# Half-width value sums, maximum rows copied by ScalarE and split by GpSimd, unread matmuls at both ends of an attention loop, and four PSUM banks for the experts' first products

### Which function is being tuned?

```python
# attention of layer 1: 16 heads of 8 features, 2048 tokens, no mask
attn = softmax(einsum('bhqd,bhkd->bhqk', q, k) * 8 ** -0.5)
out  = einsum('bhqk,bhkd->bhqd', attn, v)
# experts of layer 1: the two best of 8 experts per token, computed for all 8 and gated
score = relu(xf @ rw1 + rb1) @ rw2 + rb2
for e in range(8):
    h = relu(xf @ W1[e] + b1[e])          # 128 -> 512
    out = out + gate[:, e:e + 1] * (h @ W2[e] + b2[e])
```

### Which lines change?

1. `values` issues each value sum in two halves of 256 queries: the first where the whole stood, the second after score 3.
2. Of `minus_max` only the reduction stays on VectorE (`maximum`); GpSimd does the rest (`split_max`, three instructions). The copy of the rows goes to ScalarE, before the exponentials of step 14 of a group, and `max_rows` to the end of step 13 instead of 12. The copy of `U` goes from the middle of step 1 to the start of step 2.
3. Matmuls whose results nobody reads are issued before the loop (`keep_busy`, 128x512 on all rows, 46 in all) and, in steps 236 to 255, at the two places of the `nat` (`keep_warm`, two matmuls each on row groups 2 and 3).
4. The experts' and the router's first products use banks 0, 1, 4 and 5 in turn (`up_bank`) instead of two.

The waits on banks are rewritten to fit (`reads`, `wait_turn`).

```diff
@@ -221,7 +221,7 @@
         score_bank = [(4, 5, 7)[n % 3] for n in range(255)] + [5]
-        turn_kt, rows_kt = 2, 12
+        turn_kt, rows_kt = 2, 13
         turns = [("nat", k, pair) for k in range(17) for pair in range(2)] + [("rows", 0)] \
@@ -242,15 +242,28 @@
         def score(n):
             return bank((4, 5, 7)[n % 3])
+        def up_bank(fb):
+            return bank((0, 1, 4, 5)[fb])
         def turn_bank(*what):
             at = turn_at[what]
             return 2 * (at % 2) if at <= last_nat else at % 2
-        def turn_free(*what):
+        reads = [sum(t[0] != "rows" for t in turns[:i + 1]) for i in range(len(turns))]
+        def turn_read(*what):
+            return reads[turn_at[what]]
+        def wait_turn(engine, *what):
             at = turn_at[what]
-            return at - 1 if at <= last_nat else at
+            behind = at - 2 if at <= last_nat else at - 1
+            if behind >= 0:
+                engine.wait_ge(sem.bank_read, reads[behind])
+                if turns[behind][0] == "rows":
+                    engine.wait_ge(sem.rows_read, turns[behind][1] + 1)
         stacks = [(0, 0, tb) for tb in range(TB)] + [(1, 0, 0)] + [(0, 1, tb) for tb in range(TB)] \
             + [(1, hg, 0) for hg in range(1, HG)] + [(0, hg, tb) for hg in range(2, HG) for tb in range(TB)] \
@@ -317,13 +330,28 @@
                     pool.wait_ge(sem.st_ready, 64 * (4 * (qb - 1) + hg + 1))
                 pool.tensor_copy(Qb[:, hg, :], Qs[:, hg, cols(qb, 512)]).then_inc(sem.q_filled, 1)
+            def split_max(grp):
+                at = 3 * grp
+                pool.wait_ge(sem.m_top, grp + 1)
+                if grp:
+                    pool.wait_ge(sem.bank_ready, turn_at["rows", grp - 1] + 1)
+                mn4 = mn[:, :].rearrange("p (q g) -> p q g", g=G4)
+                pool.tensor_scalar(mhi[:, :], mn[:, :], -1.0, None, ALU.mult).then_inc(sem.m_step, 1)
+                pool.tensor_scalar(m2[:, :, 0:4], mn4, -1.0, None, ALU.mult).then_inc(sem.m_step, 1)
+                pool.wait_ge(sem.m_step, at + 2)
+                pool.tensor_tensor(m2[:, :, 4:8], m2[:, :, 0:4], mhi[:, :].bitcast(F32).rearrange("p (q g) -> p q g", g=G4),
+                                   ALU.subtract).then_inc(sem.m_step, 1)
             for hg in range(1, HG):
                 pool.wait_ge(sem.kq_done, stacks.index((1, hg, 0)) + 1)
                 fill(0, hg)
+            split_max(0)
             pool.wait_ge(sem.kq_done, len(stacks))
-            with pool.Fori(1, TB) as qb:
-                for hg in range(HG):
-                    fill(qb, hg)
+            for grp in range(1, 16):
+                split_max(grp)
+                if grp <= 12:
+                    fill((grp - 1) // 4 + 1, (grp - 1) % 4)
         @block_.scalar
@@ -477,9 +505,18 @@
                     act.activation(Qb[:, 0, :], Qs[:, 0, 0:512].bitcast(F32), ACT.Copy).then_inc(sem.first_filled, 1)
+            def copy_max_rows(grp):
+                act.wait_ge(sem.bank_ready, turn_at["rows", grp] + 1)
+                if due(grp):
+                    act.wait_ge(sem.mrow_in, 32 * grp)
+                act.activation(mT[:, :], ps[0:8, turn_bank("rows", grp), :], ACT.Copy).then_inc(sem.rows_read, 1)
             def exps(s):
+                if s % 16 == (rows_kt + 1) % 16 and 0 < s < 240:
+                    copy_max_rows(s // 16 + 1)
                 for g in range(G4):
-                    if s % 16 == 1 and g == 2 and s > 16:
+                    if s % 16 == 2 and g == 0 and s > 16:
                         act.wait_ge(sem.pv_ready, 16 * (s // 16))
                         act.activation(U[:, :], bank(6), ACT.Copy).then_inc(sem.u_copied, 1)
@@ -491,6 +528,7 @@
                     act.activation(probs[:, 4 * (s % 4) + g, :], score(n), ACT.Exp, scale=SCALE1) \
                        .then_inc(sem.exp_done, 1)
+            copy_max_rows(0)
             for s in range(256):
                 exps(s)
             act.wait_ge(sem.pv_ready, 256)
@@ -527,14 +565,14 @@
             def moe(tb):
                 for fb in range(FB):
                     act.wait_ge(sem.rh_ready, 4 * tb + fb + 1)
-                    act.activation(rh[:, fb, :], bank(4 + fb % 2), ACT.Relu, bias=mw["rb1"][:, fb:fb + 1]) \
+                    act.activation(rh[:, fb, :], up_bank(fb), ACT.Relu, bias=mw["rb1"][:, fb:fb + 1]) \
                        .then_inc(sem.rh_copied, 1)
                 def hidden(e):
                     for fb in range(FB):
                         act.wait_ge(sem.eh_ready, 32 * tb + 4 * e + fb + 1)
                         col = e * FB + fb
-                        act.activation(eh[:, e % 2, fb, :], bank(fb % 2), ACT.Relu,
+                        act.activation(eh[:, e % 2, fb, :], up_bank(fb), ACT.Relu,
                                        bias=mw["eb1"][:, col:col + 1]).then_inc(sem.eh_copied, 1)
                 act.wait_ge(sem.sc_ready, tb + 1)
@@ -780,23 +817,39 @@
             def turn_outputs(grp):
                 pe.wait_ge(sem.u_copied, grp)
-                pe.wait_ge(sem.bank_read, turn_free("turn", grp))
+                wait_turn(pe, "turn", grp)
                 for qt in range(4):
                     last = pe.transpose(ps[:, turn_bank("turn", grp), qt * P:qt * P + P], U[:, qt * P:qt * P + P], ident)
                 last.then_inc(sem.bank_ready, 1)
-            def values(s):
+            def values(s, half):
                 hg, kt = s // 16 % 4, s % 16
-                if kt == 0:
+                if kt == 0 and half == 0:
                     if due(s // 16):
                         pe.wait_ge(sem.u_copied, s // 16)
+                queries = slice(256 * half, 256 * half + 256)
                 for g in range(G4):
-                    pe.wait_ge(sem.exp_done, 4 * s + g + 1)
+                    if half == 0:
+                        pe.wait_ge(sem.exp_done, 4 * s + g + 1)
                     col = (4 * hg + g) * VW
-                    last = pe.matmul(ps[32 * g:32 * g + VW, 6, :], V[:, kt, col:col + VW],
-                                     probs[:, 4 * (s % 4) + g, :], start=(kt == 0), stop=(kt == 15))
-                last.then_inc(sem.pv_ready, 1)
+                    last = pe.matmul(ps[32 * g:32 * g + VW, 6, queries], V[:, kt, col:col + VW],
+                                     probs[:, 4 * (s % 4) + g, queries], start=(kt == 0 and half == 0),
+                                     stop=(kt == 15 and half == 1), skip_group_check=True)
+                if half:
+                    last.then_inc(sem.pv_ready, 1)
+            def keep_busy(count):
+                for i in range(count):
+                    last = pe.matmul(bank(4 + i % 2), Ks[:, 0, 0:P], Ks[:, 0, 0:512], start=True, stop=True)
+                return last
+            def keep_warm():
+                for g in (2, 3):
+                    rows = slice(32 * g, 32 * g + 32)
+                    pe.matmul(bank(g), Ks[rows, 0, 0:P], Ks[rows, 0, 0:512], start=True, stop=True)
             def step(s):
                 hg, kt = s // 16 % 4, s % 16
@@ -814,13 +867,21 @@
                 scores(0)
                 if 0 < s <= 256 - LEAD:
                     nat(s - 1 + LEAD, 1)
+                elif s > 0:
+                    if s == 256 - LEAD + 1:
+                        pe.wait_ge(sem.bank_read, reads[last_nat])
+                    keep_warm()
                 scores(1)
                 if s > 1:
-                    values(s - 2)
+                    values(s - 2, 0)
                 scores(2)
                 if s < 256 - LEAD:
                     nat(s + LEAD, 0)
+                elif s > 256 - LEAD:
+                    keep_warm()
                 scores(3)
+                if s > 1:
+                    values(s - 2, 1)
                 if kt == turn_kt and s > 16:
                     turn_outputs(s // 16)
                 if kt == rows_kt and s < 240:
@@ -837,22 +898,31 @@
                         stack(n)
                     for u in some_values:
                         value_tiles(u)
+            pe.wait_ge(sem.v_copied, NT // 2 - 2)
+            keep_busy(8)
             pe.wait_ge(sem.v_copied, NT // 2)
             for k in range(16, LEAD):
                 for pair in range(2):
                     nat(k, pair)
+                    if k > 16:
+                        keep_busy(3)
                 if k == 16:
+                    keep_busy(8)
                     max_rows(0)
+                    keep_busy(4)
+            keep_busy(2).then_inc(sem.busy_done, 1)
+            pe.wait_ge(sem.busy_done, 1)
             pe.wait_ge(sem.u_zero, 1)
             for s in range(256):
                 step(s)
-            values(254)
-            values(255)
+            for s in (254, 255):
+                for half in range(2):
+                    values(s, half)
             turn_outputs(16)
             def turn_heads(b):
-                pe.wait_ge(sem.bank_read, len(turns))
+                pe.wait_ge(sem.bank_read, reads[-1])
```

(38 more changed lines are left out.)

20 lines of the change are left out of this document (9 added, 11 removed).

### What does the profiler show before the change?

How to read it: one execution, slowest core, us unless ns; L and a number is a source line. 1 busy time by engine, 2 the same in 40 slices (tenths; PEclk the granted TensorE clock), 3 DMA queues, 4 the chain that set the end, 5 groups by cost and what they waited for, 6 DMA issues and landing times.

```text
span 1351.5 us, 17475 instructions
## 1 busy us (share of the span) xinstructions
PE 1167.3 (86%) x6846; PEld 604.4 (45%) x6846; DVE 875.6 (65%) x1244; ACT 794.4 (59%) x1423; POOL 18.0 (1%) x25
## 2 busy tenths in 40 slices
PE   4765999887888888888888888888888789999998
PEld 4533788523333333333323233323321258787877
DVE  4767333489799999999999999999920332212222
ACT  2435434342477777777777777777775553344342
POOL 0001000000000000000000000000000000000000
PEclk9896999889599999999999999999985889999999
DMA  9000000000000000000000000000000000000000
GB/s 364 1 0 0 1 0 0 1 0 0 1 2 1 1 2 1 1 1 1 2 1 2 1 1 1 1 2 1 1 1 1 0 0 1 9 1 8 0 8 8
DMA packets 5414, 14.56 MB, mean 11 GB/s; under 512 B 352, under 2 KB 4576, under 8 KB 4832
## 3 DMA queue, kind: packets, MB, share of 16 engines
q1 hardware_dynamic: 5056, 10.84, 2.1%
q10 hardware_dynamic: 288, 2.76, 0.5%
HBM read 12.29 MB, written 1.05 MB: 10 GB/s over the span
## 4 chain that ended last, share of the span: by engine, by line
PE 67%; DVE 17%; ACT 13%; issue 2%; DMA 1%; SPq 0%; DVEq 0%; ACTq 0%
PE ps L797 18%; PE ps L811 15%; DVE mx L1194 9%; ACT probs L491 9%; PE ps L914 9%; PE ps L677 5%; PE ps L679 4%; PE ps L678 4%; ACT eh L537 2%; PE ps L768 2%; PE ps L714 1%; PE ps L895 1%; PE ps L743 1%; DMA x<-x_in 1%; DVE Qs L1182 1%
## 5 line engine op out<-in xcount | busy, mean ns | idle before, releaser
L491 ACT ACTIVATE probs<-ps 128x512 f32<-128x512 f32 x1024 | 533.4, 601 | 193.2 <-PE ps L811 193.1
L1194 DVE TENSOR_REDUCE mx<-ps 128x2 f32<-128x1024 f32 x512 | 605.5, 1220 | 56.1 <-PE ps L768 55.5
L811 PE MATMUL ps<-Qb,Ks 32*128 32x512 f32 x1024 | 329.0, 494 | 71.5 <-ACT probs L491 71.5
L811 PEld LDWEIGHTS ps<-Qb,Ks 32*128 32x128 f32 x1024 | 127.5, 189 | 382.5 <-ACT probs L491 356.1
L797 PE MATMUL ps<-probs,V 128*16 128x512 f32 x2048 | 284.3, 629 | 0.0
L768 PE MATMUL ps<-Ks,Qb 32*128 32x512 f32 x1024 | 238.9, 506 | 17.7 <-DVE mx L1194 12.6
L537 ACT ACTIVATE eh<-ps,MW 128x512 f32<-128x512 f32 x128 | 88.0, 688 | 95.3 <-PE ps L679 94.5
L768 PEld LDWEIGHTS ps<-Ks,Qb 32*128 32x128 f32 x1024 | 96.2, 186 | 77.2 <-DVE mx L1194 44.8
L1331 DVE SCALAR_TENSOR_TENSOR acc<-ps,gate,acc 128x128 f32<-128x128 f32 x128 | 36.0, 344 | 129.3 <-PE ps L914 128.9
L914 PEld LDWEIGHTS ps<-MW,eh 128*128 128x128 f32 x1024 | 118.3, 192 | 2.6
L914 PE MATMUL ps<-MW,eh 128*128 128x128 f32 x1024 | 119.2, 275 | 0.0
(11 more groups left out here) (214 smaller groups left out, 1014.0 us busy)
## 6 DMA issues: line engine op xcount, KB each, us to landing
MW<-moe_in SPq DMA_DIRECT2D x1, 4454.0 KB, 24.3
FW<-ffn_in SPq DMA_DIRECT2D x1, 2824.5 KB, 12.4
SW<-spectral_in ACTq DMA_DIRECT2D x1, 1479.5 KB, 9.6
DW<-mods_in ACTq DMA_DIRECT2D x1, 1219.0 KB, 6.2
x<-x_in SPq DMA_DIRECT2D x4, 256.0 KB, 10.8
out<-x SPq DMA_DIRECT2D x4, 256.0 KB, 2.3
AW<-attn_in SPq DMA_DIRECT2D x1, 836.5 KB, 14.0
Qb<-mT SPq DMA_DIRECT2D x32, 8.0 KB
```

Source lines behind the costliest of these rows:

```text
L491: act.activation(probs[:, 4 * (s % 4) + g, :], score(n), ACT.Exp, scale=SCALE1) \
L811: pe.matmul(score(n), Ks[rows, hg, kt * P:kt * P + P], Qb[rows, hg, :], start=True, stop=True).then_inc(sem.st_ready, 1)
L1194: dve.tensor_reduce(mx[:, k // 16 % 2, k % 16 // 4, k % 4, 2 * pair:2 * pair + 2], ps[:, at:at + 2, :], AX, ALU.max).then_inc(sem.bank_rea ...
```

### What were the times without the change?

| | before |
|---|---|
| median of 3 runs (lowest, highest) | 1359.95 (1357.17, 1360.05) |
| the profiled execution: time, span | 1353.36, 1351.5 |
| mean granted TensorE clock | 0.945 |
| busy: PE | 1167.3 (86%) |
| busy: DVE | 875.6 (65%) |
| busy: ACT | 794.4 (59%) |
| busy: POOL | 18.0 (1%) |

### Faster or slower?

The edit saved 8.8% of the run time.

The changed kernel takes 1240.55 us (median; 1238.01 to 1243.09) against 1360.0 of the kernel before in the same comparison: ratio 0.9121 [0.9088, 0.9154], 119 us less. The profiled execution took 1238.01 us, its span is 1236.2. The forecast was 1252 us, with 1238 to 1300 as the range.

What follows compares the result with a forecast made beforehand. The prediction saw the kernel bound by a 2.59 us ScalarE-TensorE loop, with VectorE binding next at 2.25. From 1353.36, head +3, attention -76, tail -20 and experts -12 gave 1248, plus 4 for the median: 1252 us, range 1238 to 1300.

Steps and rivals of the forecast that it cites:

- no slip, tail at 2.42, no offset: Whole kernel: the forecast's low end, 1238 us, with no slips, tail steps of 2.42 us and nothing added for the median.
- the clock of 1.0 from 336 us on: TensorE's granted clock: a sign of being right, full clock from 336 us through the tail.
- 0.43 + 0.61 + 0.49 + 0.55 + 0.09 = 2.17 us: Attention step through ScalarE and TensorE: score, exponential, next score, half value sum, hand-over; 2.59 us before.
- (a): Attention loop: TensorE's instruction supply binds, 48 loads and matmuls making a step 2.68 us, 1340 in the end; chance 0.10.
- (b): Attention loop: a half value sum costs 0.70 us, filling and draining not shrinking; 1280 us in the end; chance 0.15.
- (d): Attention loop: a half value sum costs as much as a whole, step 2.82 us, 1381 in the end; chance 0.04.
- 555.8: Steps 0 to 235: VectorE's summed work in us (maxima, `maximum`, `normalise`, stands behind the rows), before start and slips.
- The copy moved off VectorE is therefore no gain: Row copy, once a group: VectorE would stand 0.66 us while ScalarE copies, against 0.67 for its own copy.
- 0.43 + 0.55 + (0.43 + 2 x 0.23 to 0.33) + 0.55: Tail step after step 235: scores, two half value sums and two queueing places, 2.42 to 2.62 us.
- the price of a place: Tail: cost of one matmul queueing behind another on the same row group, 0.23 to 0.33 us.
- (c): Tail: the clock falls despite the unread matmuls, tail 95 us, 1293 in the end; chance 0.08.
- At half clock the 46 would cost 9 us more: Head: extra cost of the 46 unread matmuls before the loop if the clock were half; 3 us later forecast.

Runs made afterwards that it cites:

- e12: Changed kernel with both half value sums placed together between scores 1 and 2, none behind score 3; 1333.03 us, ratio 0.9821 to the kernel before.
- e1: Changed kernel with each value sum whole again, where it stood before the change; 1343.31 us, ratio 0.9875 to the kernel before.
- e14: Changed kernel with one more VectorE memset of 128 x 128 numbers in each of steps 0 to 235; 1258.34 us, ratio 0.927.
- e5: Changed kernel without the unread matmuls at the end of the attention loop (steps 236 to 255); 1241.55 us, ratio 0.9067.
- e3: Changed kernel with the copy of the maximum rows on VectorE again; 1242.3 us, ratio 0.9131.
- e4: Changed kernel with the three small split instructions on VectorE again; 1250.64 us, ratio 0.9197.
- e2: Kernel before with only the halved value sums and the later U copy they need; 1268.11 us, ratio 0.9332.
- e13: Changed kernel without any unread matmuls, before the loop or at its end; 1236.67 us, ratio 0.9091.
- e6: Changed kernel without the unread matmuls ahead of the loop; 1237.27 us, ratio 0.9055.

### Why was the prediction right?

The mechanism was right, and it carries most of the gain. The number came out less close: 1240.55 lies near the low end of the range, where the forecast had "no slip, tail at 2.42, no offset", and the 4 us added for the median were 2.5. Two of its signs of being right failed, the clock of 1.0 from 336 us on and the tail steps near 2.5.

**The loop.** The step was "0.43 + 0.61 + 0.49 + 0.55 + 0.09 = 2.17 us", under VectorE's 2.25, so that VectorE becomes the bound. e12 and e1 show the first part (0.98 or 0.99 of value sums in the loop give 2.59 or 2.60 with the same other terms), the spacing of 0.55 to 0.56 behind a half the second, and e14 the third. Rivals (a), (b) and (d) fall with the spacing and with the step itself: 48 loads and matmuls a step are no bound down to 2.23 us, which is the step where TensorE catches up (four halves from 553.47 to 557.93 are 4.46 us). The loop itself can be read in e5 behind the last `nat`, where VectorE does not hold it:

```profile
925.81 0.63 PE L836 MATMUL ps<-probs,V 128*16 128x256 f32 x8
926.37 0.75 PE L864 MATMUL ps<-Qb,Ks 32*128 32x512 f32 x2
927.05 0.62 PE L836 MATMUL ps<-probs,V 128*16 128x256 f32 x8
```

In this gap, from 926.37 to 927.05, the second of the two scores waits for an exponential, and the half comes 0.68 behind the first score; in the other gap it is 0.43. A later step of that tail has a score at 939.60, its exponential from 940.19 to 940.79, the score that waited for it at 940.84, the half at 941.27 and the next score at 941.82: 2.22 or 2.23 us round ScalarE, 0.05 more than forecast. TensorE alone would need two times 0.43 + 0.56, or 1.98 (forecast 1.96). So VectorE sets the pace at 2.264 by 0.04 us a step only, where the sum had 0.08: with VectorE relieved further, this loop would bind again after at most some 9 us over the 236 steps (an estimate from these two figures).

The Trainium skill (TensorE: Matmul & The Clock Gate, "Wait — 56ns, not 53.3ns?") prices a MATMUL decoded in microcode at about 62 ns; 24 of them (an estimated 1.49 us) fit into a step of 2.23, 48 instructions at that price (an estimated 2.98) would not; no run shows which kind is in use.

**Steps 0 to 235: -82.7 against -76.** VectorE's work was put at 555.8, and the stretch took 556.70. The terms: a maximum 1.132 (1.124 forecast, 4 us more over 472), `normalise` 0.69 (0.68: from the end of ten maxima at 549.77 to 550.37, and the lost overlap of 0.09), the stand behind the rows 0.69 (0.66), and `maximum` 0.30 from its neighbours' 0.21 gap and the same 0.09 (0.44). The 7 us that I had added for the start and for slips were not there. By these terms the sum is 558.0, 2 over the forecast one, since the larger maximum and the smaller `maximum` partly cancel; that 555.8 came within 1 us of the stretch is in part luck.

**The edits round it.** "The copy moved off VectorE is therefore no gain" held (e3). The three small steps were worth 10.5 to 11.6 us (e4), where 9 were expected. They left to GpSimd with a wide margin, 0.78 us for all three where 1.85 was the bound, in time before the four maxima had ended:

```profile
337.99 0.26 POOL L340 TENSOR_SCALAR mhi<-mn 128x16 fp32r<-128x16 f32 x1 [45.81 <-DVE mn L1272]
338.21 0.25 POOL L341 TENSOR_SCALAR m<-mn 128x16 f32<-128x16 f32 x1
338.55 0.22 POOL L343 TENSOR_TENSOR m<-m,mhi 128x16 f32<-128x16 f32 x1
```

**The tail: -24 to -25 against -20; the size was off and the reason for the clock too.** With the clock at 1.00 in both, the tail is 56.7 with whole sums (e1) and 49.7 with halves: some 18 us of the gain are the clock, 7 the loop. The step forecast was "0.43 + 0.55 + (0.43 + 2 x 0.23 to 0.33) + 0.55", 2.55 us. TensorE in the changed kernel's tail:

```profile
911.99 0.49 PE L864 MATMUL ps<-Qb,Ks 32*128 32x512 f32 x1
912.00 0.72 PE L852 MATMUL ps<-Ks 32*128 32x512 f32 x2
912.33 0.39 PE L864 MATMUL ps<-Qb,Ks 32*128 32x512 f32 x1
912.66 0.62 PE L836 MATMUL ps<-probs,V 128*16 128x256 f32 x8
913.21 0.50 PE L864 MATMUL ps<-Qb,Ks 32*128 32x512 f32 x1
```

From score to value sum are 0.67 here (0.43 in the other gap), so the step is 0.43 + 0.56 + 0.67 + 0.56 = 2.22. But the 0.24 is not the price of a place: e5 has the same 2.22 without the unread matmuls, with 0.68 in the same gap, since the second score waits there for its exponential. The two places that the sum added to the step, 0.46 to 0.66, are the term that was too large: over TensorE's own 1.98 they can have added 0.24 at most, and that lies behind the wait for ScalarE. In e1 too a tail step is 2.59, as the warm ones of before, where its expectation had 0.3 more for the unread matmuls. The Trainium skill (TensorE: Matmul & The Clock Gate, "Part 3: Packing small matmuls — row/col tiling") has a weight load in the open where the row group is the same, which gave the estimate of 0.39 for a place. The trace bears this out in part: the queued score starts 0.34 behind the first (911.99 to 912.33), while the experts' products, each on all rows, follow each other 0.23 apart.

What holds the clock in the tail is not settled by one cause. Before (whole sums, no unread matmuls) it was 0.66 on average; with whole sums and unread matmuls it is 1.00 (e1, tail 56.7), with halves and none it is 1.00 (e2, e5, e13). Either is enough there, both are not needed. Rival (c) was wrong, but not only by the unread matmuls that I had counted on: the clock held without them as well. TensorE was busy 39.53 of 40 us in e2's tail and 62.95 of 74.80 before; that this is what holds the clock is not shown.

**The head: +4.9 against +3** (+3.7 in the six runs with a head of 77.4). A turn took 1.32 to 1.34 us instead of the forecast 1.22:

```profile
341.62 0.50 PE L805 MATMUL ps<-Ks,Qb 32*128 32x512 f32 x2
342.05 0.96 PE L845 MATMUL ps<-Ks 128*128 128x512 f32 x3
342.94 0.50 PE L805 MATMUL ps<-Ks,Qb 32*128 32x512 f32 x2
```

"At half clock the 46 would cost 9 us more" was the reason to find them worth it; the comparison that mattered was with leaving them out, and e6 shows that half clock in the first steps costs 0.2 to 1.3 us once VectorE sets the pace, against 4.2 to 5.4 in the head. Nor did the 46 keep the clock up: it was 0.76 and 0.90 from 355 to 365 us.

**The experts: -13.5 against -12.** With four banks the products follow each other without a gap, 0.23 apart, where the earlier trace rows had 0.48 and 0.35:

```profile
1095.51 0.39 PE L717 MATMUL ps<-hT,ew 128*128 x1
1095.74 0.39 PE L715 MATMUL ps<-hT,ew 128*128 x1
```

The third block (from L715 at 1095.74 on) starts 0.23 behind the second's last product. 13.5/36 is 0.375 a time (32 and four router stages), 0.37 forecast. In all, the stages give +4.9 - 82.6 - 25.2 - 0.3 - 13.5 and +1.3 of scatter ahead of the first `nat`, -115 between the two profiled spans, where +3 - 76 - 20 - 12 = -105 was forecast.

### What carries over to other kernels?

A chain that runs in a loop through two engines is shortened by what is taken out of the loop, not by what is made cheaper: the same matmuls in two portions, one on each side, took 0.38 us off the loop (2.60 to 2.22), and in one place nothing (e12). Once the loop is shorter, the next bound is the engine whose work per step comes next, and its own row (back-to-back time times count, and what it does once a group) gave the stretch within 1 us, in part because two errors cancelled; a margin for slips was not needed. How near the bound after that one lies is worth a sum as well: here it was 0.04 us a step away. Work that keeps a clock up has to be weighed against the kernel as it will then be: with VectorE as the bound, a cold start of TensorE cost 0.2 to 1.3 us, and the unread matmuls took 4.2 to 5.4.

### What did the runs show of the hardware?

- The granted clock fell in the first steps of the loop although TensorE had run unread matmuls at 1.00 up to them: to 0.76 for 5 us with the halves spread (0.50 for 5 us in e5), to 0.50 from 360 to 370 with the halves together, and to 0.50 to 0.60 from 350 to 400 with whole sums, with the same matmuls ahead of it. Why it fell, and why it stayed down that long in e1, is open.
- A memset of 128 x 4 between two maxima cost 0.009 us a step (0.14 a group) although it takes 0.06, one of 128 x 128 0.08 of its 0.17: about 0.05 to 0.09 of a small VectorE instruction goes into the overlap of its neighbours.
- Two sets of eight 256-column matmuls in a row take 0.99 us, one alone 0.56, one set of eight with 512 columns 0.98: filling and draining is some 0.12 us once, as the 0.43 + 0.12 of the prediction had it.
- In the profiled executions the time ahead of the first `nat` differs by up to 12 us; behind it, stages of the same code differ by some 1 us. This holds for the profiled executions alone: the runs of e1 spread over 15 us, with mean clocks from 0.946 to 0.960.
